# Two-layer gated linear attention on eight cores: the second layer cut along time into four early and four late units

## The chip, the cores and the metric

One Trainium2 chip, all 8 cores. Four batch elements times two halves of the frequency axis give eight independent cores; no core sends anything to another. The metric is device microseconds of the slowest core, the median of the runs. The kernel before has 187.54 us (three runs, 186.83 to 187.98).

## The reference, cut to what matters

The input x is (4, 32, 128, 64): batch, channel C, time T, frequency Q. Two layers have the same form. The first runs along frequency for each time line, the second along time for each frequency column, and causally:

```python
u = layernorm_over_channels(x)                    # mean and variance over C
f = unfold(u)                                     # each token: 2 neighbours x 32 channels = 64
q, k, v, r = f @ Wq, f @ Wk, f @ Wv, f @ Wr       # 4 heads of 32
gk = log_sigmoid(f @ Wg1 @ Wg2) / 32
g = softly_decayed_causal_attention(q, k, v, gk)  # 4 heads, scores q.k * exp(sum of gk between them)
o = g / rms(g) * gn * silu(r)
y = deconv(o @ Wo, two taps) + bias + x           # the input of the second layer
```

The second layer does the same with sequences of 127 tokens along time, one for each frequency column, and adds y at the end.

## The kernel before

**Tiling.** A core owns 32 frequency positions. Tokens stand in units of 512 columns (S). The first layer has 8 units g = 0 to 7, of 16 time lines each, in two halves kh = 0 to 15 (a line needs a window of 64 positions for its 32 queries). The second layer has 8 units g = 8 to 15, kh = 16 to 23: each holds 4 whole frequency columns of 128 time steps (TILES = 4).

**Steps of a unit**, with the tensor each one writes and its line: F, the unfolded tokens (DMAs of `load_group`, L298, or copies L396 and L563); on TensorE `project_z` (L805, L806), `project_v` (L815, L816), `project_q`, `project_k`, `project_r` (L821, L822), `sum_gate` (L852, L853: decay sums by a product with a triangle); on ScalarE `gate_exp`, `copy_v` (L408), `gate_log`, `decay_exp_q`, `decay_exp_k`, `exp_r`, `copy_r`, `sigmoid_log`, `square_o`, `log_ms`, `factor`; on VectorE `cap_gate`, `max_gate`, `split_gate_hi`, `decay_q` (L628), `decay_k` (L635), `mask_scores` (L643 for layer one, L649 for layer two), `cap_exp_r`, `out_r`, `factor_log`. The scores of the second layer are `scores1(g, x)` (L900): x picks two of the four heads, each head with its own 32 rows of the array; a call has 8 fp32 products with 128 keys as the stationary operand and 128 queries moving, and fills pAO with 1024 columns. `mask_scores` turns them into AT, half of them zeros above the diagonal. `attend1(g)` (L914) has 16 products, one for each column and head, each with its own 32 columns of the array. In the first layer `scores0` is L866 and `attend0` L885. `mean_square` is L923. An fp32 product shows as two weight loads and two products in the records.

**Ends of the layers.** Finished units (og) go through `head0` (L940) in pieces: units 0 to 3, 4 and 5, 6, 7. `store` adds the residual and writes Y (L695). `mean_x`, `center`, `square_x`, `var_x`, `log_x`, `exp_x`, `norm_x`, `split_hi`, `split_lo` normalise Y in chunks 4 to 7 into U1. A unit of the second layer holds all 128 time steps of its columns, so its first, unit 8, needs the last piece of the first layer. The second layer's end has piece 4 (units 8 to 11, `head1`, L960, `store` L709) and pieces 5 to 8 (a unit each, 8 products L953 and 4 additions L704 of 32 partitions each), followed by the stores of Z (L315).

**Order.** All orders are written out by hand, one list for each engine. VectorE, ScalarE and POOL run theirs strictly, SP issues `load_group` and `spread_q` in its own order, and every step waits on semaphores. `keep_clock` (L766), a helper for products that only keep TensorE busy, is defined and never called. POOL does `gate_lo` (L345) and `og` (L353).

## Time and profile before

| | |
|---|---|
| median of 3 runs | 187.54 us (186.83 to 187.98) |
| the profiled execution | 186.25 us |
| its slowest core's span | 184.5 us (all cores 181.6 to 184.5) |
| granted TensorE clock, mean | 0.962 on that core |
| TensorE busy | 158.7 us, 86% |
| VectorE busy | 151.4 us, 82% |
| ScalarE busy | 134.2 us, 73% |
| POOL busy | 50.5 us, 27% |

The profiled execution's time is 1.75 us more than its slowest core's span. A row of the timeline has start, length, engine, line, operation, output and inputs, and in brackets how long the engine stood idle before and what released it. PE is TensorE's products, PEld its weight loads, DVE VectorE, ACT ScalarE.

### The profile page before, as it was taken

What the parts mean: (1) busy time and instruction counts of PE and PEld (TensorE: products, weight loads), DVE (VectorE), ACT (ScalarE), POOL (GpSimd) and SP (SyncE); (2) the same over time, 40 slices, a digit from 0 to 9 for tenths busy, and PEclk for the clock granted to TensorE, in tenths of its full rate; (3) what the DMA queues carried; (4) which work ended last, traced back from release to release, by engine and by line L of the source; (5) the groups of instructions that cost most, each with busy time, mean ns of one, the idle gap of its engine ahead of it and who ended that gap; (6) DMA issues with size and microseconds to landing.
All of it is one profiled execution on the core that took longest, in us unless ns stands there. A gap on an engine that the chain in (4) does not pass through costs nothing. (4 is left out here: it accounts for less than half of the span.)

```text
span 184.5 us, 5873 instructions; the slowest of 8 cores (181.6 to 184.5 us)
## 1 busy us (share of the span) xinstructions
PE 158.7 (86%) x2264; PEld 112.0 (61%) x2264; DVE 151.4 (82%) x272; ACT 134.2 (73%) x257; POOL 50.5 (27%) x49
## 2 busy tenths in 40 slices
PE   1986989999779799999999828799999999999940
PEld 1655767777457668774775427576676666656620
DVE  1379799999958889998698954799989898777995
ACT  2289799998939499896669574879877766864750
POOL 7500042222405253445102200222052326112220
PEclk9998899999999999999999975999999999999995
DMA  5911413332153144300110011100010000001011
GB/s 131 236 66 34 79 28 65 72 54 36 46 89 68 46 64 125 91 21 11 50 32 4 2 21 52 32 16 24 22 32 21 7 4 0 5 5 57 0 31 29
DMA packets 21596, 8.34 MB, mean 45 GB/s; under 512 B 17280, under 2 KB 20448, under 8 KB 21568
## 3 DMA queue, kind: packets, MB, share of 16 engines
q1 hardware_dynamic: 20976, 7.27, 17.5%
q0 software_dynamic: 176, 0.35, 0.8%
q10 hardware_dynamic: 416, 0.35, 0.8%
q8 instruction: 18, 0.29, 0.7%
q14 instruction: 10, 0.08, 0.2%
HBM read 2.52 MB, written 0.52 MB: 16 GB/s over the span
## 5 line engine op out<-in xcount | busy, mean ns | idle before, releaser
L345 POOL TENSOR_TENSOR gate_lo<-gate,gate_hi 128x512 f16<-128x512 f32 x22 | 26.6, 1210 | 83.7 <-DVE gate_hi L607 83.7
L353 POOL TENSOR_TENSOR og<-o_r,fac 128x512 f32<-128x512 f32 x14 | 17.9, 1278 | 42.6 <-ACT fac L481 19.7
L649 DVE TENSOR_TENSOR AT<-pAO,CONST 128x1024 f32<-128x1024 f32 x16 | 19.5, 1220 | 3.6 <-PE pAO L900 3.3
L402 ACT ACTIVATE gexp<-pGV 128x512 f32<-128x512 f32 x24 | 14.5, 603 | 9.4 <-PE pGV L806 9.2
L805 PE MATMUL pGV<-Whi,F 128*128 128x128 f16 x96 | 14.4, 230 | 8.0 <-DVE F L563 4.7
L600 DVE SCALAR_TENSOR_TENSOR gate<-pGV,gln 128x512 f32<-128x512 f32 x24 | 16.5, 687 | 4.1 <-ACT gln L414 3.9
L900 PE MATMUL pAO<-QI,ki 32*128 32x128 f32 x256 | 18.6, 282 | 0.9 <-DVE AT L649 0.7
L643 DVE TENSOR_TENSOR AT<-pAO,CONST 128x1024 f32<-128x1024 f32 x16 | 19.3, 1217 | 0.0
L866 PE MATMUL pAO<-Qbd,ki 128*64 128x128 f32 x256 | 16.8, 278 | 2.7 <-DMA Qbd<-QI 2.6
L900 PEld LDWEIGHTS pAO<-QI,ki 32*128 32x128 f32 x256 | 15.6, 186 | 5.7 <-issue 3.9
L635 DVE TENSOR_TENSOR ki<-pQK,ek 128x512 f32<-128x512 f32 x24 | 16.4, 685 | 2.1 <-ACT ek L431 1.6
L805 PEld LDWEIGHTS pGV<-Whi,F 128*128 128x128 f16 x96 | 9.7, 102 | 13.1 <-issue 9.5
L414 ACT ACTIVATE gln<-gcap 128x512 f32<-128x512 f32 x24 | 15.2, 632 | 2.3 <-DVE gcap L593 2.2
L866 PEld LDWEIGHTS pAO<-Qbd,ki 128*64 128x64 f32 x256 | 13.7, 136 | 5.0 <-DMA Qbd<-QI 4.0
L821 PE MATMUL pQK<-F,Whi 128*128 128x512 f16 (+1 forms) x48 | 16.7, 351 | 0.0
L822 PE MATMUL pQK<-F,Wlo 128*128 128x512 f16 (+1 forms) x48 | 16.6, 349 | 0.0
L425 ACT ACTIVATE eq<-pC 128x256 f32<-128x256 f32 (+1 forms) x24 | 10.8, 450 | 6.8 <-PE pC L853 6.8
L593 DVE TENSOR_SCALAR gcap<-gexp 128x512 f32<-128x512 f32 x24 | 10.2, 427 | 5.9 <-ACT gexp L402 5.7
L815 PE MATMUL pGV<-Whi,F 128*128 128x128 f16 x96 | 14.1, 227 | 0.9 <-ACT v L408 0.9
L806 PE MATMUL pGV<-Wlo,F 128*128 128x128 f16 x96 | 14.5, 231 | 0.0
L408 ACT ACTIVATE v<-pGV 128x512 f32<-128x512 f32 x24 | 14.4, 599 | 0.0
L431 ACT ACTIVATE ek<-pC 128x512 f32<-128x512 f32 x24 | 14.3, 594 | 0.0
(135 smaller groups left out, 395.1 us busy)
## 6 DMA issues: line engine op xcount, KB each, us to landing
Qbd<-QI SPq DMA_DIRECT2D x64, 32.0 KB, 1.9
X<-in_x SPq DMA_DIRECT2D x4, 260.0 KB, 6.0
F<-U0hi SPq DMA_DIRECT2D x14, 64.0 KB, 2.4
F<-U0lo SPq DMA_DIRECT2D x14, 64.0 KB, 2.5
XRES<-in_xres SPq DMA_DIRECT2D x1, 512.0 KB, 4.3
F<-U1hi SPq DMA_DIRECT2D x14, 32.0 KB, 1.9
F<-U1lo SPq DMA_DIRECT2D x14, 32.0 KB, 1.9
Wraw<-in_proj ACTq DMA_DIRECT2D x1, 256.0 KB, 7.4
```

Source lines behind the costliest of these rows:

```text
L345: nc.gpsimd.tensor_tensor(gate_lo[kh % 2][:], gate[kh % 2][:], gate_hi[kh % 2][:], ALU.subtract).then_inc(gate_lo_ready, 1)
L353: nc.gpsimd.tensor_tensor(og[:, g % PG, :], o_r[g % 2][:], fac[:], ALU.mult).then_inc(og_ready, 1)
L414: nc.scalar.activation(gln[kh % 2][:], gcap[kh % 2][:], ACT.Ln, bias=1.0).then_inc(gln_ready, 1)
L600: nc.vector.scalar_tensor_tensor(gate[kh % 2][:], pGV[:, 0], -1.0 / UW, gln[kh % 2][:], ALU.mult, ALU.max).then_inc(gate_ready, 1)
L635: nc.vector.tensor_tensor(ki[kh % NK][:], pK, ek[kh % 2][:], ALU.mult).then_inc(ki_ready, 1)
L643: nc.vector.tensor_tensor(to[:].rearrange("p (a w q) -> p a w q", w=2, q=OWN), pA[:, x, :].rearrange("p (a q) -> p a q", q=OWN).unsqueeze( ...
L649: nc.vector.tensor_tensor(to[:].rearrange("p (a t) -> p a t", t=P), pA.rearrange("p x (j t) -> p (x j) t", t=P), mask1.unsqueeze(1).broadc ...
L805: nc.tensor.matmul(pGV[:, 0, j], tok, Whi[n][:, 0, :], start=True, stop=False)
L821: nc.tensor.matmul(to, Whi[n][:, m, :], moving, start=True, stop=False)
L822: return nc.tensor.matmul(to, Wlo[n][:, m, :], moving, start=False, stop=True)
L866: a = nc.tensor.matmul(pA[w * WIN:(w + 1) * WIN, x, j * H * OWN:(j + 1) * H * OWN], ki[kh % NK][:, line * WIN:(line + 1) * WIN], Qbd[g % 2 ...
L900: a = nc.tensor.matmul(pA[:, i, t], ki[kh % NK][r, t], QI[g % 2][r, t], start=True, stop=True)
```

## The change

The second layer is cut along time. Units 8 to 11 are early: 8 frequency columns and the first 64 positions of time each (a zero token and 63 tokens). Units 12 to 15 are late: the same columns and the last 64 tokens. An early unit has keys and queries of the same half; a late one has 64 queries and all 128 keys, 64 of them kept from the early unit in KI1 and v. The parts:

- `scores_early` has 32 products of 64 keys by 64 queries and one mask of 1024 columns; `scores_late` two calls of 16 products of 128 keys by 64 queries, with a mask each. There are 4 + 8 masks in the second layer and not 16.
- `attend_early` and `attend_late` have 32 products of 64 queries each. Between the two halves of the early ones stand new waits (`first_heads`, `first_lines`), since both write the same banks.
- Unit 8 needs only chunk 4 of the normalisation (the first 64 lines); chunks 5 to 7 feed the late units.
- `copy_v` of the second layer has two ACTIVATEs of 64 partitions, where it had one of 128. `keep_edges` and `copy_shared` are two small new copies on ScalarE.
- `head_late` adds four products of two columns to its eight; `residual_late` adds Y by eight products with a unit matrix; `store` of a late piece is one instruction on 128 partitions and 130 columns in place of four on 32 partitions.
- `load_group` of the second layer reads 8 pieces of 64 elements per partition, where it read one of 512.
- XRES is loaded from POOL's queue, no longer from SP's. All lists of all engines are written anew, those of the first layer too. There are no products that only keep TensorE busy, before or after.

The diff, cut to its core (the lists of ScalarE and VectorE and TensorE's list of the first layer are left out):

```diff
-CHUNKS1 = (((0, 1, 2, 3), (0, QL)), ((4, 5), (0, QL)), ((6, 7), (0, QL // 2)), ((6, 7), (QL // 2, QL)))
+CHUNKS1 = ((0, 1, 2, 3), (4, 5), (6,), (7,))
...
-        U1 = [sb(f"U1{a}", [P, QL * T + 2], F16) for a in ("hi", "lo")]
+        U1all, ULall = sb("U1", [P, 2, QL, PITCH], F16), sb("UL", [P, 2, QL, PITCH], F16)
+        U1, UL = ([t[:, a] for a in range(2)] for t in (U1all, ULall))
...
                         else:
-                            part, tokens = U1[a][C * b:C * b + C, sg * S + k:sg * S + k + S], F[g % NF][row:row + C, 0, :]
+                            count = LATE - HALF if g == G0 + NA else HALF
+                            part = (UL if sg else U1)[a][C * b:C * b + C, :, sg + k:sg + k + count]
+                            tokens = F[g % NF][row:row + C, 0, :].rearrange("p (q t) -> p q t", q=QL)[:, :, 0:count]
...
-            load_group(5); load_group(6); spread_q(6); spread_q(7); spread_q(8); load_group(7); spread_q(9)
-            sp.dma_start(XRES[:, :], xres).then_inc(xres_in, DMA)
-            spread_q(10); spread_q(11); spread_q(12); spread_q(13); spread_q(14); spread_q(15); load_group(8); load_group(9)
-            load_group(10); load_group(11); load_group(12); load_group(13); load_group(14); load_group(15); store_rows(4)
-            store_rows(5); store_rows(6); store_rows(7); store_rows(8)
+            load_group(5); load_group(6); spread_q(6); spread_q(7); load_group(7); spread_q(8); spread_q(9); spread_q(10)
+            spread_q(11); spread_q(12); spread_q(13); spread_q(14); spread_q(15)
+            sp.wait_ge(zeroed, 2)
+            load_group(8); load_group(9); load_group(10); load_group(11); load_group(12); load_group(13); load_group(14)
+            load_group(15); store_early(); store_late(0); store_late(1); store_late(2); store_late(3)
...
             def copy_v(kh):
                 act.wait_ge(v_done, kh + 1)
+                if kh >= KH0:
+                    b, late = (kh - KH0) % NA, (kh - KH0) // NA
+                    act.wait_ge(att_done, KH0 - NV + 2 * b + 2)
+                    for w in range(2):
+                        rows = slice(w * HALF, w * HALF + HALF)
+                        to = v[2 * b + (w ^ late)][rows]
+                        nc.scalar.activation(to[:, ::-1, :] if late else to, pGV[rows, 1], ACT.Copy, scale=1.0 / UW).then_inc(v_ready, 1)
+                    return
                 if kh >= NV:
...
+            def keep_edges():
+
+                act.wait_ge(og_ready, logs_before(G0 + NA))
+                nc.scalar.activation(ogE[:, :, ::-1], og[:].rearrange("p b (q t) -> p b q t", q=QL)[:, :, :, HALF - 1],
+                                     ACT.Copy).then_inc(edge_ready, 1)
...
             def decay_k(kh):
...
+                    b, late = (kh - KH0) % NA, (kh - KH0) // NA
+                    if kh == KH0 + 2:
+                        dve.wait_ge(a_done, KH0 - 2)
+                    blocks = KI1[b].rearrange("p (j a t) -> p j a t", a=4, t=HALF)
+                    to = blocks[:, ::-1, 2:0:-1, :] if late else blocks[:, :, 0:4:3, :]
+                    k, decay = (t.rearrange("p (j w t) -> p j w t", w=2, t=HALF) for t in (pK, ek[kh % 2][:]))
+                nc.vector.tensor_tensor(to, k, decay, ALU.mult).then_inc(ki_ready, 1)
...
+                    mask, w = (maskA, HALF) if g < G0 + NA else (maskB, 2 * HALF)
+                    nc.vector.tensor_tensor(to[:].rearrange("p (a t) -> p a t", t=w),
+                                            pA.rearrange("p x (j t) -> p (x j) t", t=w),
+                                            mask.unsqueeze(1).broadcast_to([P, 2 * S // w, w]), ALU.mult).then_inc(at_ready, 1)
...
                 else:
+                    last = nc.vector.tensor_scalar(ZB[:, p - HEADS0 - 1, :], pOut[p][:, 0:OUT_B], cols[1][:, 2:3], None, ALU.add)
...
+            def scores_early(g):
...
+                pe.wait_ge(qi_ready, kh + 1)
+                pe.wait_ge(ki_ready, kh + 1)
+                pe.wait_ge(at_ready, masks_before(g, 0))
+                for x in range(2):
+                    if x == 1:
+                        pe.wait_ge(first_heads, kh - KH0 + 1)
+                    for q in range(QL):
+                        w = q % 2
+                        for i in range(2):
+                            r = slice(DH * (2 * x + i), DH * (2 * x + i + 1))
+                            at = (x * TILES + q // 2) * HALF
+                            a = nc.tensor.matmul(pA[w * HALF:(w + 1) * HALF, i, at:at + HALF],
+                                                 keys[r, q, w * HALF:(w + 1) * HALF], QI[kh % 2][r, q * HALF:(q + 1) * HALF],
+                                                 start=True, stop=True)
+                    a.then_inc(a_done if x == 1 else first_heads, 1)
...
+            def scores_late(g, x):
...
+                keys = KI1[kh - KH0 - NA].rearrange("p (j w s) -> p j w s", w=2, s=2 * HALF)
...
+                pe.wait_ge(at_ready, masks_before(g, x))
                 for j in range(TILES):
-                    t = slice(j * P, (j + 1) * P)
-                    for i in range(2):
-                        r = slice(DH * (2 * x + i), DH * (2 * x + i + 1))
-                        a = nc.tensor.matmul(pA[:, i, t], ki[kh % NK][r, t], QI[g % 2][r, t], start=True, stop=True)
+                    for w in range(2):
+                        for i in range(2):
+                            r, at = slice(DH * (2 * x + i), DH * (2 * x + i + 1)), (2 * j + w) * HALF
+                            a = nc.tensor.matmul(pA[:, i, at:at + HALF], keys[r, TILES - 1 - j, 1 - w], QI[kh % 2][r, at:at + HALF],
+                                                 start=True, stop=True)
                 a.then_inc(a_done, 1)
 
...
+            def attend_early(g):
...
+                for w in range(2):
+                    if w == 1:
+                        pe.wait_ge(first_lines, b + 1)
+                    for j in range(TILES):
+                        for h in range(H):
+                            r, q = slice(DH * h, DH * h + DH), (2 * j + w) * HALF
+                            a0 = (h % 2 * 2 * TILES + h // 2 * TILES + j) * HALF
+                            o = nc.tensor.matmul(pO[r, q:q + HALF], v[2 * b + w][w * HALF:(w + 1) * HALF, j, r],
+                                                 AT[m // 2 % 2][m % 2][w * HALF:(w + 1) * HALF, a0:a0 + HALF], start=True, stop=True)
+                    o.then_inc(att_done if w == 1 else first_lines, 1)
...
+            def attend_late(g):
...
-                o.then_inc(att_done, 2)
+                    for w in range(2):
+                        for h in range(H):
+                            r, q = slice(DH * h, DH * h + DH), (2 * j + w) * HALF
+                            a0 = h % 2 * S + q
+                            o = nc.tensor.matmul(pO[r, q:q + HALF], v[2 * b + 1 - w][:, TILES - 1 - j, r],
+                                                 AT[m // 2 % 2][h // 2][:, a0:a0 + HALF], start=True, stop=True)
+                o.then_inc(att_done, 1)
...
+            def head_early(p):
...
+            def residual_late(p):
+
+                b = p - HEADS0 - 1
+                for j in range(TILES):
+                    for w in range(2):
+                        q = QL - 1 - 2 * j - w
+                        line = Y[C * b:C * b + C, q * T + HALF - 1:(q + 1) * T]
+                        nc.tensor.matmul(pOut[p][C * j:C * j + C, w * (HALF + 1):(w + 1) * (HALF + 1)], unit32[C * b:C * b + C, :],
+                                         line, start=w == 0, stop=False, skip_group_check=True)
+
+            def head_late(p):
...
+                pe.wait_ge(edge_ready, 1)
+                for j in range(TILES):
+                    o = pOut[p][C * j:C * j + C, 0:OUT_B].rearrange("p (q t) -> p q t", q=2)
+                    nc.tensor.matmul(o[:, :, 0], E[1][:, 1, :], ogE[:, b, 2 * j:2 * j + 2], start=False, stop=False, skip_group_check=True)
                 for k in range(KS):
+                    for j in range(TILES):
+                        o = pOut[p][C * j:C * j + C, 0:OUT_B].rearrange("p (q t) -> p q t", q=2)
+                        seqs = og[:, b, :].rearrange("p (q t) -> p q t", q=QL)[:, 2 * j:2 * j + 2, :]
+                        last = nc.tensor.matmul(o[:, :, k:k + HALF], E[1][:, k, :], seqs, start=False, stop=k == KS - 1, skip_group_check=True)
...
-            mean_x(5); head0(2); head0(3); var_x(5)
-            pe.wait_ge(y_ready, 4)
+            mean_x(5); head0(2); var_x(5)
+            pe.wait_ge(y_ready, 3)
             pe.wait_ge(xln_ready, 5)
-            mean_x(6)
-            pe.wait_ge(o_r_ready, 8)
-            mean_x(7); var_x(6)
+            mean_x(6); attend0(7, 0); var_x(6); attend0(7, 1)
             pe.wait_ge(w_ready[1], 1)
             pe.wait_ge(xln_ready, 7)
-            project_z(16); project_v(16); project_k(16); var_x(7); project_z(17); project_v(17)
+            project_z(16); project_v(16); project_k(16)
+            pe.wait_ge(msln_ready, 7)
+            mean_square(7); project_z(17); project_q(16)
             pe.wait_ge(tri_ready[1], 1)
             pe.wait_ge(msln_ready, 8)
-            sum_gate(16, 8); project_q(16); project_z(18); project_v(18); project_q(17); sum_gate(17, 8); scores1(8, 0)
-            project_k(17); project_z(19); project_r(8, 18); scores1(8, 1); project_q(18); project_v(19); sum_gate(18, 9)
+            sum_gate(16, 8); project_v(17); head0(3); project_z(18); project_q(17)
+            pe.wait_ge(y_ready, 4)
+            pe.wait_ge(o_r_ready, 8)
+            mean_x(7); sum_gate(17, 8); project_v(18); scores_early(8); project_r(8, 18); var_x(7); project_z(19)
+            project_v(19); project_k(17); project_q(18); sum_gate(18, 9)
             pe.wait_ge(xln_ready, 8)
-            attend1(8); scores1(9, 0); project_r(9, 19); project_k(18); project_z(20); mean_square(8); sum_gate(19, 10)
-            scores1(9, 1); project_q(19); project_v(20); project_k(19); project_z(21); project_r(10, 20); scores1(10, 0)
-            attend1(9); sum_gate(20, 11); scores1(10, 1); project_k(20); project_q(20); project_z(22); project_r(11, 21)
-            project_k(21); mean_square(9); project_v(21); scores1(11, 0); attend1(10); sum_gate(21, 12); project_q(21)
-            project_z(23); scores1(11, 1); project_r(12, 22); mean_square(10); scores1(12, 0); attend1(11); project_q(22)
-            project_v(22); sum_gate(22, 13); scores1(12, 1); mean_square(11); project_r(13, 23); project_k(22); attend1(12)
-            scores1(13, 0); project_q(23); project_k(23); sum_gate(23, 14); scores1(13, 1); mean_square(12); project_v(23)
-            project_r(14, 24); scores1(14, 0); attend1(13)
+            attend_early(8); scores_early(9); project_r(9, 19); project_k(18); mean_square(8); project_z(20); sum_gate(19, 10)
+            project_q(19); attend_early(9); scores_early(10); project_k(19); project_r(10, 20); project_z(21); project_q(20)
+            mean_square(9)
+            pe.wait_ge(tri_ready[2], 1)
+            sum_gate(20, 11); scores_early(11); attend_early(10); project_k(20); project_z(22); project_r(11, 21)
+            project_v(20); mean_square(10); project_q(21); scores_late(12, 0); attend_early(11); scores_late(12, 1)
+            sum_gate(21, 12); project_k(21); mean_square(11); project_v(21); project_z(23); project_r(12, 22); attend_late(12)
+            scores_late(13, 0); project_k(22); sum_gate(22, 13); project_v(22); project_q(22); mean_square(12)
+            project_r(13, 23); scores_late(13, 1)
             pe.wait_ge(gate_ready, 24)
-            head1(4); scores1(14, 1); mean_square(13)
+            head_early(4); attend_late(13); scores_late(14, 0); sum_gate(23, 14); project_v(23); project_q(23); project_k(23)
+            project_r(14, 24); scores_late(14, 1); mean_square(13)
             pe.wait_ge(r_raw_ready, 15)
-            project_r(15, 24); scores1(15, 0); attend1(14)
-            pe.wait_ge(v_ready, 24)
-            head1(5); scores1(15, 1); mean_square(14); attend1(15)
+            project_r(15, 24); scores_late(15, 0)
+            pe.wait_ge(v_ready, 32)
+            residual_late(5); attend_late(14); scores_late(15, 1)
             pe.wait_ge(y_ready, 5)
-            head1(6)
+            residual_late(6); mean_square(14); attend_late(15); head_late(5)
             pe.wait_ge(msln_ready, 15)
-            mean_square(15)
+            mean_square(15); head_late(6)
             pe.wait_ge(y_ready, 6)
-            head1(7); head1(8)
+            residual_late(7); residual_late(8); head_late(7); head_late(8)
 
```

## Rows read from the trace of the kernel before

**Rows 1.** The page: busy tenths of the span in 40 slices, and the granted clock.
```profile
PE   1986989999779799999999828799999999999940
DVE  1379799999958889998698954799989898777995
ACT  2289799998939499896669574879877766864750
PEclk9998899999999999999999975999999999999995
```

**Rows 2.** Windows: stretch and length, then busy PE, PEld, DVE, ACT, POOL; clock; DMA.
```profile
20.00:100.00 80.00, 74.82 (x1286) 55.30 (x1287) 71.12 (x125) 66.07 (x132) 25.51 (x21) 1.00 0.26 54
100.00:120.00 20.00, 14.69 (x156) 10.00 (x150) 13.74 (x29) 13.43 (x30) 2.44 (x2) 0.83 0.11 25
120.00:160.00 40.00, 38.54 (x518) 26.73 (x514) 35.66 (x55) 30.67 (x60) 11.21 (x9) 1.00 0.06 15
...
110.00:115.00 5.00, 4.25 (x31) 3.65 (x32) 2.24 (x4) 2.07 (x5) 0.00 (x0) 0.50 0.20 52
...
175.00:180.00 5.00, 2.64 (x51) 1.25 (x42) 4.73 (x11) 2.60 (x5) 1.26 (x1) 1.00 0.12 29
```

**Rows 3.** Timeline from the first piece's Y to the second layer's first product.
```profile
85.87 1.11 DVE L695 SCALAR_TENSOR_TENSOR Y<-pAO,cols,XRES 128x512 f32<-128x512 f32 x1
...
104.21 0.75 DVE L585 SCALAR_TENSOR_TENSOR U1lo<-xn,gb,U1hi 128x512 f16<-128x512 f32 x1
...
104.88 0.43 DVE L695 SCALAR_TENSOR_TENSOR Y<-pQK,cols,XRES 128x128 f32<-128x128 f32 x1
...
110.26 0.27 PE L805 MATMUL pGV<-Whi,F 128*128 128x128 f16 x1 [2.76 <-DVE F L563]
```

**Rows 4.** Groups by line and form: count, busy us, mean ns, idle before.
```profile
L649 DVE TENSOR_TENSOR AT<-pAO,CONST 128x1024 f32<-128x1024 f32 x16 | 19.5, 1220 | 3.6 <-PE pAO L900 3.3
...
L900 PEld LDWEIGHTS pAO<-QI,ki 32*128 32x128 f32 x256 | 15.6, 186 | 5.7 <-issue 3.9 <-DVE AT L649 0.6 <-DVE QI L628 0.4
...
L866 PEld LDWEIGHTS pAO<-Qbd,ki 128*64 128x64 f32 x256 | 13.7, 136 | 5.0 <-DMA Qbd<-QI 4.0 <-issue 0.4
...
L914 PEld LDWEIGHTS pAO<-AT,v 128*32 128x32 f32 x256 | 6.5, 109 | 2.4 <-DVE AT L649 1.7
...
L408 ACT ACTIVATE v<-pGV 128x512 f32<-128x512 f32 x24 | 14.4, 599 | 0.0
...
L396 ACT ACTIVATE F<-U0hi 32x512 f16<-32x512 f16 x4 | 2.5, 624 | 0.1
...
L528 DVE COPY Wraw<-pC 128x128 f32<-128x128 f32 x1 | 0.3, 291 | 1.6 <-PE pC L758 1.6
```

**Rows 5.** Timeline: calls of scores, attention and mean square.
```profile
95.51 1.97 PE L866 MATMUL pAO<-Qbd,ki 128*64 128x128 f32 x32
...
98.46 1.26 PE L885 MATMUL pAO<-AT,v 128*32 128x64 f32 x64
...
171.31 1.16 PE L900 MATMUL pAO<-QI,ki 32*128 32x128 f32 x16
...
172.40 0.30 PEld L923 LDWEIGHTS pQK<-osq,ones 128*128 128x128 f32 x2
...
173.92 1.08 PE L914 MATMUL pAO<-AT,v 128*32 128x128 f32 x32 [0.39 <-DVE AT L649]
```

**Rows 6.** Timeline of the end, on DVE and PE.
```profile
178.78 0.69 DVE L685 TENSOR_TENSOR og<-o_silu,fac_ln 128x512 f32<-128x512 f32 x1
179.51 1.43 DVE L704 SCALAR_TENSOR_TENSOR Z<-pGV,cols,Y 32x128 f32<-32x128 f32 x4
...
179.53 0.64 PE L953 MATMUL pQK<-og,E 128*32 128x127 f32 x16 [0.90 <-DVE og L685]
180.97 1.45 DVE L704 SCALAR_TENSOR_TENSOR Z<-pQK,cols,Y 32x128 f32<-32x128 f32 x4
```

**Rows 7.** DMA issues: count, KB each, median us to landing.
```profile
F<-U0hi SPq DMA_DIRECT2D x14, 64.0 KB, 2.4
...
F<-U1hi SPq DMA_DIRECT2D x14, 32.0 KB, 1.9
```

431 lines of the change are left out of this document (229 added, 202 removed).

## The prediction

> **What bounds the kernel now.** I read the busy tenths of the page first [rows 1]. TensorE shows 9 in nearly every slice of both layers, VectorE 8 or 9, ScalarE 7 to 9. Then the windows [rows 2]: in the first layer (20 to 100 us) PE is busy 74.8 of 80 us, VectorE 71.1, ScalarE 66.1; in the second (120 to 160) 38.5, 35.7 and 30.7 of 40. So no stage has one clear bound: three engines near 94%, 89% and 80% hand work to each other, and an edit counts by the share of time in which its engine ends the wait. Records of products overlap, so PE's 96% overstates its need.
>
> Two places are thin. Between 100 and 120 us PE is busy 14.7 of 20, and in 110 to 115 its granted clock is 0.50, the lower of its two levels (1.2 and not 2.4 GHz), after an idle stretch of 2.76 us [rows 2, 3]. Here unit 8 waits for the last piece of the first layer. The end is the other: from the last og, VectorE works alone on eight additions of 32 partitions [rows 6].
>
> **The transition: -5.5 us.** The idle time is 20 - 14.7 = 5.3 us. The half clock makes the 4.25 busy us of 110 to 115 about 2.1 longer than at full clock. Together 7.4 us are there to gain. The first 64 lines' Y is written at 85.87 and U1's first chunk at 104.21, though only a list's place made it late [rows 3]; the new unit 8 needs no more. But it doesn't start at once. In the new list of TensorE `project_z(16)` stands behind `log_x(6)`, so behind piece 6's Y (104.88 before), and shares the bank of that variance. Before, some 5.4 us lay between that Y and the first product at 110.26 [rows 3]; I give the new list 2 to 3 of these, and let the last attention and mean square of layer one fill PE there. Ends: -3 (only the idle stretch in front of L805 goes) and -7.4 (all). I take -5.5.
>
> **Late scores: +5 us.** A call now has 8 products with 128 keys loaded and 128 queries moving. Its 16 records take 1.16 us; less the last one's 0.28 that is 0.059 us a record, with two heads' rows side by side [rows 5]. The new call has 16 products, 32 records: 128 keys loaded as before, 64 queries moving. The columns streamed are the same, the loads double. What does a load cost? 109 ns with 32 columns, 136 with 64, 186 with 128 [rows 4]: 0.8 ns a column, 107 ns for 128. Two loads in a row take 0.30 us together, so they start 0.11 apart [rows 5]. With two rows of heads side by side, 32 loads need 32 x 0.11 / 2 = 1.8 us, with the last record 2.05. So loads become the bound of the call: +0.9 each, 8 calls, +7.2 us of PE. Low end 0 (loads hidden, 1.16 stays), high end +9.3 (a record keeps its 0.059 and the drain doubles too). PE ends most waits in a stage where it is this full, but not all: I count 0.7 of 7.2, +5.
>
> The Trainium skill has a rule against this form. TensorE: Matmul & The Clock Gate, The mechanism, says that a weight load runs beside a product in flight only when the two use different row groups. By it each row group would take 16 x (0.107 + 0.053) = 2.6 us, and the call about 2.85. The trace speaks against it: under that rule today's call would need 8 x (0.107 + 0.107) + 0.28 = 2.0 us, and it takes 1.16 [rows 5]. It stays a rival with a small chance.
>
> **Early units: -2 us together.** Four masks of 1.22 us go from VectorE, 4.9 us [rows 4]; VectorE is busy 89% and shares the bound, so I count a third, -1.5. Ends 0 and -4.9. Early scores: 64 columns loaded (0.05 us) and 64 moving, in four tiles of the array. L885, also 64 moving in four tiles, takes 1.26 us for 64 records, 0.0165 each [rows 5]; that makes 32 x 0.0165 + 0.22 = 0.75 us a half, and 1.1 if only two tiles run at once. Twice that and a wait between (0.1 to 0.2, estimated from the 0.22 in which such a product ends) is 1.7 for 2 x 1.16 = 2.3 before: -0.6. Attention: two halves of 0.75 and a wait, 1.6 for 1.08: +0.5. Both cancel within 0.5 us over four units; with the lower need of VectorE I keep -0.5. Sum -2.
>
> **Late attention: +0.5.** 32 products of 64 columns cost 1.26 where 16 of 128 cost 1.08 [rows 5]: 0.18 x 4 = 0.7, of it 0.5 on the path.
>
> **Heads and residual: +1.6.** Per late piece 8 residual products (16 records of some 65 columns, 0.4 to 0.8 us between the spacing of L885 and no overlap) and four tiny ones (0.2): about 0.8 x 4 = 3.2 us of PE. Half of it falls in the end, where PE is busy only 2.64 of 5 us [rows 2]: +1.6. Ends 0 and 3.2.
>
> **The end: -1.8.** After the last og at 179.47 come 1.43 and 1.45 us of L704 [rows 6]. The new `store` reads 130 columns on 128 partitions once; the nearest row is L528, 128 columns from PSUM in 0.29 [rows 4]. So the path is a head product of 0.64, now nearer 0.9 with its small ones, plus 0.3: 1.2 in place of 2.95. The eight additions ahead of it go too, but stand beside ScalarE's chain. Ends -1.0 and -2.8.
>
> **ScalarE: +0.6.** `copy_v` in two parts: 128x512 takes 0.60, 32x512 takes 0.62 [rows 4], so partitions buy nothing, and each of 8 calls costs 0.6 more, 4.8 us. ScalarE is busy 77% in 120 to 160 [rows 2]; idle time hides most, I count an eighth. If late units are PE-bound it is all hidden; if early ones have ScalarE as their fullest engine it costs up to 2.4.
>
> **Nothing:** the loads of F. Shorter pieces make 256 packets of 128 bytes per DMA. Layer one's loads have such pieces and land in 2.4 us instead of 1.9 [rows 7], units ahead of use; only unit 8's is exposed, +0.5, taken in the 5.5. SP issues them behind `spread_q(15)`, as before. XRES on POOL's queue is 512 KB, far from POOL's work. The strided `decay_k` writes as many elements. The missing dummy products change nothing: there were none. **The rewritten list of layer one:** -0.7, as its steps and durations are the same; ends -3 and +2, since 80 us at 94% on PE leave 5.2 idle [rows 2].
>
> **Sum.** -5.5 + 5 - 2 + 0.5 + 1.6 - 1.8 + 0.6 - 0.7 = -2.3 us, against the profiled execution's 186.25: 183.95. The median of the runs is 187.54, 0.7% above it; so 183.95 x 1.007 = 185.2 us.
>
> **The rivals.**
> A, loads are hidden: scores stay at 1.16, or PE has slack that the mask's relief opens. Then the +5 goes: 186.25 - 7.3 = 178.95, times 1.007 is 180.2. For it: two row groups already overlap loads with products. Against it: 186 ns a load.
> B, slower: the four late units become purely PE-bound. Per unit PE gains 1.8 (scores), 0.2 and 0.8, 2.8 us; four units 11.2, all of it on the path, and ScalarE's 0.6 and the waits in the early units take back the relief of the masks: -5.5 + 11.2 - 1.8 + 0.6 = +4.5, 190.75, times 1.007 is 192.0. The point from which it decides: the time comes out above before when more than 0.60 of those 11.2 us (6.7) stay on the path and the masks help nothing, or 0.84 (9.4) with the masks and the list as I count them; my sum has 7.1 there.
> C, the transition isn't filled: the chain from piece 6 to `log_x(6)` and a second half-clock stretch stay; only 2 us come back: 183.95 + 3.5 = 187.45, times 1.007 is 188.7. For it: the PSUM bank shared with that variance. Against it: in the new list the last scores and attention of layer one stand beside that chain.
> D, the skill's rule above: each call 0.8 us dearer than I count, 8 x 0.8 x 0.7 = +4.5, 188.45, so 189.8.
>
> **How the numbers follow.** A 0.22, mine 0.36, B 0.18, C 0.19, D 0.05. About 1% (1.9 us) is what a measurement of this kernel can tell from no change: bounds 185.7 and 189.4. Mine has its own range of 182 to 188, so 0.25 of its 0.36 is faster and the rest the same. Faster: 0.22 + 0.25 + a little of C, 0.49. Slower: B 0.16, C and D 0.09, 0.25. Same: 0.26. The range takes A with its transition at full and most of B: 178 to 191.5. The likeliest is 185.2.
>
> **What would show it.** The calls of `scores_late` at 2.0 to 2.1 us on PE (1.2: A; 2.8: D); weight loads 0.11 apart in each row group. Twelve masks of 1.22 us. First product of layer two at 104 to 107 us, beside `attend0(7)`, with no slice at half clock behind it (C: idle over 2 us ahead of it). PE busy at 97% or more in the late units, and VectorE under 80% there (B: PE's gaps are gone and the late units take 10 us each). `store` of the last pieces at 0.3 each, the span's end 3.5 to 4 us behind the last og, where it is 5.0 now. I am wrong in kind if the late units run at the pace of the early ones, or if ScalarE, with its split copies, ends most of VectorE's and PE's waits.

## The result, and the profile after

The changed kernel took 192.25 us in the median of six runs (190.4 to 196.73), the kernel before 187.48 beside it (186.83 to 187.98). The ratio is 1.0215, 95% interval 1.0178 to 1.0252: slower, clear of noise and by about 2%, where 185.2 us and a gain were forecast, and outside the range. A ratio leaves out executions that are slow as a whole (three of these six), a median takes all; this kernel's own times spread so much (190.4 to 196.73) that both are given below.

The profiled execution took 192.08 us, its slowest core 190.3. The page's slices, to be held against [rows 1]:

```profile
PE   1968989997969998699999869996999999999992
...
DVE  1379699998979999868999498996568566865773
...
PEclk9995799999999999999999999997599579999998
```

TensorE is now full to the end, VectorE falls to 4 to 8 in the second half of layer two. The clock's dip behind the middle (the transition) is gone, and two new ones stand at slices 28 to 29 and 32 to 33. PE shows a 6 in slice 28, where the first begins, and 9 in the other three. Windows of core 0, the slowest (length; busy PE, PEld, DVE, ACT, POOL; granted clock; DMA), to be held against [rows 2]:

```profile
100.00:120.00 20.00, 17.02 (x316) 12.05 (x316) 15.73 (x30) 16.60 (x34) 2.62 (x3) 1.00 0.17 29
120.00:160.00 40.00, 37.98 (x743) 26.91 (x741) 28.58 (x49) 28.55 (x57) 9.77 (x9) 0.83 0.09 15
...
132.00:140.00 8.00, 7.91 (x125) 4.77 (x125) 3.08 (x5) 4.42 (x8) 1.70 (x2) 0.62 0.12 18
148.00:156.00 8.00, 8.00 (x64) 5.86 (x64) 4.50 (x8) 3.57 (x7) 2.14 (x2) 0.57 0.00 0
```

In 148 to 156 us PE is busy 8.00 of 8 us, and the granted clock is 0.57 on average, so for most of it the lower of the two levels. Core 1 of the same execution has full clock there, and ends at 182.2 us. It makes 153 products where core 0 makes 64, in part because it is already further on in its list:

```profile
120.00:160.00 40.00, 38.35 (x817) 27.28 (x806) 31.26 (x51) 31.39 (x60) 11.23 (x9) 0.96 0.09 14
...
148.00:156.00 8.00, 8.00 (x153) 6.30 (x152) 4.81 (x8) 7.53 (x16) 2.02 (x2) 1.00 0.01 4
```

Where the two stretches begin is in core 0's timeline of PE (start, duration):

```profile
127.92 1.39 PE L1000 MATMUL pAO<-AT,v 64*32 64x64 f32 x64
129.24 1.12 PE L963 MATMUL pAO<-QI,Qbd 32*64 32x64 f32 x39
131.51 1.00 PE L963 MATMUL pAO<-QI,Qbd 32*64 32x64 f32 x25 [1.15 <-issue]
...
142.82 1.08 PE L1027 MATMUL pAO<-osq,ones 128*128 128x512 f32 x2
...
144.25 2.00 PE L980 MATMUL pAO<-QI,X 32*128 32x64 f32 x32
146.19 1.39 PE L1000 MATMUL pAO<-AT,v 64*32 64x64 f32 x64
147.58 3.08 PE L980 MATMUL pAO<-QI,X 32*128 32x64 f32 x32
...
152.28 1.91 PE L1027 MATMUL pAO<-osq,ones 128*128 128x512 f32 x2
```

`scores_late(12, 0)`, `attend_early(11)` and `scores_late(12, 1)` stand without a gap: 5.5 us in which no product uses more than 64 rows of the array. The third takes 3.08 us where the first took 2.00, and the mean square behind them 1.91 where it took 1.08.

The first stretch begins otherwise. The clock falls at 131.2 us, behind `attend_early(9)` and 39 of the 64 records of `scores_early(10)`, in 1.15 us for which PE stands idle in the middle of that call, with nothing named that it waited for. The traces of the changed kernel (three executions, 24 cores) keep the two kinds apart. 21 cores have a stretch that begins at 141 to 149 us, and in the 4.5 us ahead of it PE was idle for 0.1 us. 17 have one that begins at 121 to 133 us, and there PE was idle for 0.35 to 1.6 us of the 4.5; the halt in `scores_early(10)` stands on all 24 cores, 0.65 to 1.70 us long. So the change has two places at which the clock falls, and only the later one has PE full ahead of it.

The groups of core 1, to be held against [rows 4, 5]:

```profile
L712 DVE TENSOR_TENSOR AT<-pAO,CONST 128x1024 f32<-128x1024 f32 x12 | 14.7, 1222 | 5.9 <-PE pAO L980 5.7 <-PE pAO L963 0.2
...
L444 ACT ACTIVATE v<-pGV 64x512 f32<-64x512 f32 x16 | 9.4, 588 | 0.5 <-PE pGV L875 0.3
L980 PE MATMUL pAO<-QI,X 32*128 32x64 f32 x128 | 8.0, 273 | 0.0
L980 PE MATMUL pAO<-QI,Qbd 32*128 32x64 f32 x128 | 8.0, 273 | 0.0
L980 PEld LDWEIGHTS pAO<-QI,X 32*128 32x128 f32 x128 | 7.5, 187 | 1.1 <-issue 0.8 <-DVE AT L712 0.2
```

Eight calls in 16.0 us, 2.00 each, and VectorE's masks wait 5.7 us for them. The end, on core 1, to be held against [rows 6]:

```profile
177.76 0.69 DVE L750 TENSOR_TENSOR og<-o_silu,fac_ln 128x512 f32<-128x512 f32 x1
...
178.60 0.62 PE L1082 MATMUL pQK<-og,E 128*32 128x128 f32 x16
179.29 0.35 DVE L770 TENSOR_SCALAR ZB<-pQK,cols 128x130 f32<-128x130 f32 x1 [0.56 <-PE pQK L1082]
```

The last og ends at 178.45, the span at 182.2: 3.75 us, 5.0 before. And the first product of layer two on core 1, which stood at 110.26 [rows 3]:

```profile
104.27 0.65 PE L944 MATMUL pAO<-AT,v 128*32 128x64 f32 x32
104.85 0.23 PE L864 MATMUL pGV<-Whi,F 128*128 128x128 f16 x1
```

**A clock of the units.** ScalarE squares o once per unit, so these rows date units 8, 11, 12 and 15. Core 0 of before (span 184.5):

```profile
126.41 0.60 ACT L462 ACTIVATE osq<-pAO 128x512 f32<-128x512 f32 x1
...
150.93 0.60 ACT L462 ACTIVATE osq<-pAO 128x512 f32<-128x512 f32 x1
...
156.57 0.60 ACT L462 ACTIVATE osq<-pAO 128x512 f32<-128x512 f32 x1 [0.80 <-PE pAO L914]
...
175.07 0.60 ACT L462 ACTIVATE osq<-pAO 128x512 f32<-128x512 f32 x1
```

Core 0 of the changed kernel in another execution, `a_again` below, with full clock throughout layer two (span 182.9):

```profile
121.86 0.58 ACT L502 ACTIVATE osq<-pAO 128x512 f32<-128x512 f32 x1
...
143.42 0.60 ACT L502 ACTIVATE osq<-pAO 128x512 f32<-128x512 f32 x1 [0.70 <-PE pAO L1000]
...
150.01 0.62 ACT L502 ACTIVATE osq<-pAO 128x512 f32<-128x512 f32 x1
...
174.81 0.59 ACT L502 ACTIVATE osq<-pAO 128x512 f32<-128x512 f32 x1
```

Core 0 of the execution profiled first, the one of the windows above (span 190.3):

```profile
123.24 0.58 ACT L502 ACTIVATE osq<-pAO 128x512 f32<-128x512 f32 x1
...
147.64 0.60 ACT L502 ACTIVATE osq<-pAO 128x512 f32<-128x512 f32 x1 [0.69 <-PE pAO L1000]
...
157.50 0.62 ACT L502 ACTIVATE osq<-pAO 128x512 f32<-128x512 f32 x1
...
182.30 0.59 ACT L502 ACTIVATE osq<-pAO 128x512 f32<-128x512 f32 x1
```

At full clock the changed kernel is 4.5 us ahead at unit 8 and 7.5 at unit 11, gives 7.2 back by unit 15 (31.4 us for 24.1), and ends 1.6 us ahead. But core 0 is the slowest of before. Against the average of its eight cores (squares at 125.3, 149.6 and 173.8 us, end at 183.2) the changed kernel is 3.5 us ahead at unit 8 and 6.2 at unit 11, 1.0 behind at unit 15, and ends 0.3 ahead. The slow core loses another 7.4: 1.4 ahead of unit 8 (already there at unit 7's square, which differs by 2 us between the cores of before too), 2.8 between units 8 and 11, 3.3 between 11 and 12.

### The profile page after: what moved, and what is told of

Its sections match the earlier page's. It is cut to its first block, busy times and chain, and to the rows that moved or that the text cites. A ratio compares the mean times of both kernels' runs of the same rounds, so it can differ in the third digit from the quotient of the medians.

```text
span 190.3 us, 7087 instructions; the slowest of 8 cores (182.2 to 190.3 us)
## 1 busy us (share of the span) xinstructions
PE 168.7 (89%) x2872; PEld 119.8 (63%) x2872; DVE 145.8 (77%) x257; ACT 138.3 (73%) x267; POOL 51.4 (27%) x49
## 4 chain that ended last, share of the span: by engine, by line
PE 49%; SPq 18%; ACT 10%; issue 8%; DVE 7%; DMA 6%; DVEq 0%; ACTq 0%
SPq L336 12%; PE pAO L980 9%; SPq L326 6%; PE pAO L1027 5%; DMA Qbd<-QI 4%; PE pAO L1000 3%; PE pQK L880 3%; PE pAO L963 2%; PE pAO L925 2%; PE pQK L881 2%; PE pAO L1018 2%; PE pGV L864 2%; DMA X<-in_x 2%; PE pC L880 2%; PE pAO L1044 1%
## 5 line engine op out<-in xcount | busy, mean ns | idle before, releaser
L925 PE MATMUL pAO<-Qbd,ki 128*64 128x128 f32 x256 | 17.8, 279 | 2.9 <-DMA Qbd<-QI 1.6
L712 DVE TENSOR_TENSOR AT<-pAO,CONST 128x1024 f32<-128x1024 f32 x12 | 14.7, 1221 | 7.5 <-PE pAO L980 5.7
L705 DVE TENSOR_TENSOR AT<-pAO,CONST 128x1024 f32<-128x1024 f32 x16 | 19.4, 1214 | 0.0
L864 PE MATMUL pGV<-Whi,F 128*128 128x128 f16 x96 | 14.1, 227 | 6.0 <-DMA F<-U0lo 2.7
L502 ACT ACTIVATE osq<-pAO 128x512 f32<-128x512 f32 x16 | 9.6, 599 | 8.7 <-PE pAO L1018 4.6
L911 PE MATMUL pC<-tri,gate_hi 128*128 128x128 f16 x96 | 14.1, 227 | 0.6 <-DVE gate_lo L665 0.3
L1027 PE MATMUL pAO<-osq,ones 128*128 128x512 f32 x24 | 14.5, 690 | 0.0
L644 DVE TENSOR_SCALAR gcap<-gexp 128x512 f32<-128x512 f32 x24 | 11.1, 461 | 4.3 <-ACT gexp L434 4.2
L477 ACT ACTIVATE er<-pC 128x512 f32<-128x512 f32 x16 | 9.6, 600 | 6.6 <-PE pC L881 6.5
L679 DVE TENSOR_TENSOR QI<-pQK,eq 128x256 f32<-128x256 f32 (+1 forms) x24 | 12.1, 503 | 2.9 <-ACT eq L465 2.6
L912 PE MATMUL pC<-tri,gate_lo 128*128 128x128 f16 x96 | 14.1, 227 | 0.0
```

What stands on the lines that cost most here:

```text
L705: nc.vector.tensor_tensor(to[:].rearrange("p (a w q) -> p a w q", w=2, q=OWN), pA[:, x, :].rearrange("p (a q) -> p a q", q=OWN).unsqueeze( ...
L864: nc.tensor.matmul(pGV[:, 0, j], tok, Whi[n][:, 0, :], start=True, stop=False)
L925: a = nc.tensor.matmul(pA[w * WIN:(w + 1) * WIN, x, j * H * OWN:(j + 1) * H * OWN], ki[kh % NK][:, line * WIN:(line + 1) * WIN], Qbd[g % 2 ...
L1027: nc.tensor.matmul(p_ms(g), ones32[:], osq[:], start=True, stop=True).then_inc(ms_done, 1)
```

## The experiments

Two theories: **L**, the late units are bound by TensorE's work, the 128-column loads above all, and half clock is a by-product; **G**, the stretches at half clock make the loss, and what brings them is the row of narrow products. Each group of runs had the kernel before beside it on the same chip, and ratios are to that.

**First four.** `a_again` is the changed kernel. `a_halves` splits the keys of a late score product, so that it loads 64 columns and four tiles of the array work at once:

```
-   for i in range(2):
-       a = matmul(pA[:, i, at:at + HALF], keys[r, TILES - 1 - j, 1 - w], ...)
+   for m in range(2):
+       for i in range(2):
+           a = matmul(pA[m * HALF:(m + 1) * HALF, i, at:at + HALF],
+                      keys[r, TILES - 1 - j, 1 - w, m * HALF:(m + 1) * HALF], ...)
```

`a_dummies` puts one product on the whole array, of no use to the result, ahead of every scores and attention call, 20 in all:

```
+   keep_clock(1, pA[:, 0])   # scores_early, scores_late
+   keep_clock(1, pO)         # attend_early, attend_late
```

`a_both` does both.

> The changed kernel unaltered, beside the others on the same chip. Theory G (clock gate): the late units are bound by TensorE, and in the second layer the granted clock falls to 0.5 for one or two stretches of 3 to 7 us on each core although PE's records show it 95% busy or more; cores with more such time are longer, by about 0.8 us for each us of it (core 0 of the profile after has 13.7 us of it and 190.3 us, core 1 has 3.4 us and 182.2). Theory L (loads alone): the loss is the 0.9 us that each of the eight scores_late calls costs more, and the clock is the same as before. Both expect about 191 us. G expects half-clock stretches behind 120 us on most cores, L none.

> scores_late with 32 products of 64 keys by 64 queries in four tiles of the array, in place of 16 products of 128 keys. If the bound of a call are its weight loads in two row groups (2.0 us a call), four tiles side by side give 64 records x 0.0165 + 0.22 = 1.3 us a call, 0.7 x 8 = 5.6 us less of TensorE. L expects 191 - 5 = 186 us. G expects less than that, about 188 to 190: TensorE is freed, but the small products do as little for the clock as before, and more idle time may bring more half clock.

> One full-array fp32 product (two records, 0.21 us together) ahead of each scores_early, each of the two calls of scores_late, each attend_early and attend_late: 20 of them, +4.3 us of TensorE where it is the bound. L expects +4, 195 us. G: if the dummies hold the clock, the half-clock stretches behind 120 us go (about 7 to 10 us of them, worth 6 to 8 us), 187 to 189 us; if they don't hold it, 195.

> Both edits. L expects 186 + 4 = 190 us. G expects that with the freed TensorE the dummies cost little and the clock stays at 1.00 behind 120 us: 183 to 185 us, faster than before.

Measured, with before at 186.17: `a_again` 189.98, ratio 1.0217 (1.0147 to 1.0288). `a_halves` 188.97, 1.0156 (1.0105 to 1.0207), a ratio that rests on one execution. `a_dummies` 199.06 (195.58 to 199.91); a ratio would count only the 195.58, which is 5 to 6 us above `a_again` and so about what its 4.3 us of products cost, L's 195 and not G's 187 to 189. The dips stayed (clock 0.91 to 0.97 over 120 to 175 us on all eight cores), so G's hope in them fell. `a_both` 187.0, 0.9978 (0.9947 to 1.0009): with the halves under them the same 20 products cost nothing net. Neither theory in its plain form foretold that pair.

**Order instead of products.** `b_order` keeps the halves and makes six turns in TensorE's list, so that a projection or gate sum stands between attention and scores. Two of them:

```
-   scores_early(11); attend_early(10); project_k(20)
+   scores_early(11); project_k(20); attend_early(10)
-   scores_late(12, 0); attend_early(11); scores_late(12, 1); sum_gate(21, 12); project_k(21)
+   scores_late(12, 0); project_k(21); attend_early(11); sum_gate(21, 12); scores_late(12, 1)
```

The other three kernels have halves and extra products: `b_early_d` one in each early call (8), `b_late_d` one in each late call (12), `b_more` two in each early and one in each late (28, some 6.0 us).

> On the version with halved late scores: no product is added, but the second layer's list of TensorE is turned at six places so that a full-array product (project_k or sum_gate) stands between an attention call and the scores call that followed it directly. G, in the form that runs of narrow products (32 or 64 rows of the array) bring the clock down: fewer and shorter half-clock stretches behind 120 us than with the halved scores alone (there 0 to 13.6 us a core), 186 us or less where the halved scores alone had 188. If only waits of TensorE bring it down, or the order is worth nothing, 188 as before.

> Halved late scores, and dummy products only in the four early units (8 of them, +1.7 us of TensorE). The stretches that begin at 127 to 131 us, behind attend_early(9) and scores_early(10), should go; those at 145 and 170 us stay. G expects about 187; that the dummies do nothing: 189 or more.

> Halved late scores, and dummy products only in the four late units (12 of them, +2.6 us of TensorE). The stretches at 145 and 170 us should go, that at 127 to 131 stays. G expects about 187; that the dummies do nothing: 190.

> Halved late scores, two dummies at each place of the early units and one at each of the late ones (28 products, +6.0 us of TensorE against 4.3 in the run with one everywhere, which took 186 to 187 us). If the clock is what is left to win, no stretch behind 120 us stays on any core and the spread of the cores goes: 185 us. If one dummy already did all that dummies can do, 188.

Measured, before at 187.03: `b_order` 186.25, 0.9949 (0.9903 to 0.9995); `b_early_d` 188.36, 1.012 (1.0039 to 1.020); `b_late_d` 188.58, 1.0107 (1.0044 to 1.017); `b_more` 187.84, 0.9991 (0.9947 to 1.0035). Extra products in the early or in the late units alone thus fell short of G's 187. With 28 of them the clock over 120 to 175 us is 0.99 or 1.00 on all eight cores of the profile; the clock can be bought, but its price eats the gain. Order gives at least as much (0.9949, the intervals overlap) without their price.

**Each cause alone.** `c_orderonly` has the six turns without the halves. `c_order2` has halves and a seventh turn, `scores_early(10)` behind `project_r(10, 20)`. `c_less` leaves out half of the late score products (`for w in range(1)`: of every tile the second half of the queries, so half of the late scores aren't computed). `c_masks` makes each early mask twice, which gives VectorE back what the change took.

> The changed kernel (1.0217 of before) with the six turns of TensorE's list alone, scores_late as it is with its 128-column loads. G (half clock): the halves and the turns add up; the turns took 0.0207 of the ratio from the version with halves, so here they take as much: ratio 1.001, about 187.5 us, at most two cores with a half-clock stretch between 125 and 175 us. L (loads bind the late units): the calls of scores_late stay at 2.0 us and with them most of the loss: ratio 1.012 or more, 189.5 us, whatever the clock does.

> Halves and the six turns, with a seventh: scores_early(10) behind project_r(10, 20), since TensorE still waits 0.6 us between the halves of scores_early(10), and the one core with a half-clock stretch near 132 us has it behind that wait. G: the stretch goes from the cores that had it, ratio 0.990, 185.3 us; no core below 0.965 of granted clock. L, or any theory in which the wait's place does not matter: ratio as with six turns, 0.995 +- 0.003.

> The changed kernel with half of the products of scores_late left out (those of the second half of each tile's queries, so half of the late scores are not computed): a call goes from 2.0 to about 1.1 us, 8 calls, 7.2 us of TensorE less. L, late units purely PE-bound: the whole 7.2 us comes off, 190.0 to 182.8, ratio 0.983. The prediction's share of 0.7: 5 us off, 185.0, ratio 0.994. G: the narrow work is shorter but stands in the same places, so the half-clock stretches of 3.4 us behind it stay on half of the cores, and less than 4 us come off: 186.5, ratio 1.002.

> The changed kernel with the mask of each early unit made twice (same values), which gives VectorE back the 4 x 1.22 = 4.9 us that the change took from it, in the early units. The prediction counted a third of them on the path: +1.5 us, ratio 1.030. If VectorE shares no bound behind the transition (TensorE and its clock alone set the time): +0 to 0.5 us, ratio 1.022 to 1.024. If the early units were VectorE-bound: +4 or more, ratio 1.043.

Measured, before at 186.94: `c_orderonly` 190.75, 1.0171 (1.0108 to 1.0234); `c_order2` 183.75, **0.9792** (0.9731 to 0.9852); `c_less` 183.72, 0.9842 (0.9788 to 0.9896); `c_masks` 192.27, 1.0301 (1.0263 to 1.034). `c_orderonly` met L's number and missed G's, `c_order2` gained more than either had said. `c_less` is L's number too: 0.0375 of the ratio less than `a_again`, 7.0 us, for 8 x (2.00 - 1.11) = 7.1 us of PE less. Its calls on core 5:

```profile
146.68 1.11 PE L980 MATMUL pAO<-QI,X 32*128 32x64 f32 x16
```

That reads as if all of this PE time were on the path. But `c_less` also has shorter stretches: one of over 4 us on 4 of 8 traced cores, where the changed kernel has one on 16 of 24. Between cores with the same stretches (a single short one near 130 us, or near 144), unit 15's square comes 5.5 to 5.8 us earlier behind unit 7's: 0.8 of the 7.1, not far from the 0.7 of the forecast, and the rest of the 7.0 is clock. `c_masks` cost 1.6 us by its ratio, the forecast's 1.5. Squares of units 7, 8 and 9 on its core 1:

```profile
105.19 0.60 ACT L503 ACTIVATE osq<-pAO 128x512 f32<-128x512 f32 x1
...
121.91 0.58 ACT L503 ACTIVATE osq<-pAO 128x512 f32<-128x512 f32 x1
...
129.14 0.58 ACT L503 ACTIVATE osq<-pAO 128x512 f32<-128x512 f32 x1
```

Unit 8 takes 16.72 us, 15.46 in `a_again` (from 106.40 to 121.86); unit 9 takes 7.23 for 6.13. The first two extra masks of 1.22 us are there nearly in full. The late units swallow nothing: from unit 12's square to unit 15's it is 24.8 us on every traced core of both kernels. Between cores with the same stretches, unit 15's square comes 3.3 to 3.9 us later behind unit 7's. So most of the 4.9 us of masks is on the path, and that the ratio shows only 1.6 is the clock again: 2 of 8 traced cores of `c_masks` have a stretch of over 4 us, 16 of 24 of the changed kernel. That it equals the forecast's third is luck.

**The two by two on one chip.** The turns alone had given nothing, the halves alone a little, both together 4%. That could be the chips.

> The changed kernel once more, as the corner of a 2 x 2 on one chip: ratio 1.022 of before, 190 to 192 us, half-clock stretches between 125 and 155 us on at least six cores. By neither theory does this run differ from the earlier ones.

> Four-tile scores_late alone. Measured before: 1.0156. G (half clock decides, over the slowest core): stretches stay on most cores, ratio 1.014 to 1.018, so 0.6% of the 2.2% back. L (TensorE's work decides): a call costs 1.2 us and not 2.0, 6.4 us less, and with c_less, where 7.2 us less brought 3.8%, the ratio should be 1.022 - 0.034 = 0.988.

> The seven turns of TensorE's list alone, the calls of scores_late at 2.0 us. G with an interaction: some core keeps a stretch, and the late units stay TensorE-bound, ratio 1.010 to 1.015. If the effects add, turns alone are worth what they are on top of halves, 1.0156 to 0.979: 3.6%, so ratio 0.985.

> Halves and seven turns, the same file as c_order2, on another chip: ratio 0.979 +- 0.006 if the gain is the kernel's; over 0.99 if it was the chip's. Interaction: its gain over d_again is over twice the sum of the gains of d_halves and d_turns7; additive: equal to the sum within 0.8%.

Measured, before at 186.37: `d_again` 191.01, 1.0197 (1.0131 to 1.0262); `d_halves` 187.22, 0.9893 (0.9844 to 0.9942); `d_turns7` 190.61, 1.0173 (1.0096 to 1.025); `d_both7` 183.39, **0.9826** (0.9773 to 0.9879). By the rule set down beforehand this is additive: 3.0 and 0.2 against 3.7%. `d_halves` came out at L's number, not at G's. Medians of all executions look otherwise, 3.8 and 0.4 against 7.6 us, but nine of the thirteen of `d_halves` are among those that a ratio leaves out. The same file had 1.0156 as `a_halves` and 0.9893 here, so a comparison between groups of runs, as of `b_order` with `a_halves`, can be off by more than the effect that it is after; `c_order2` and `d_both7`, one file too, differ by 0.3%. What the turns do is seen better core by core, since the time is that of the slowest of eight. All executions of each form, by the span and mean granted clock that every core shows:

| form | cores | mean span | cores at clock 0.978 or more | their mean span | mean of the slowest of 8 | the same, executions that a ratio counts |
|---|---|---|---|---|---|---|
| changed | 144 | 186.8 | 8% | 182.8 | 190.2 | 188.7 |
| turns (6 or 7) | 88 | 184.8 | 35% | 182.4 | 188.7 | 188.0 |
| halves | 136 | 181.8 | 23% | 179.3 | 185.7 | 183.3 |
| halves, 7 turns | 96 | 179.0 | 36% | 178.7 | 181.9 | 181.2 |
| before | 568 | 183.5 | 3% | 182.1 | 185.8 | 184.7 |

(Before has its half clock in the transition, where PE stood idle for want of data.) In all forms a core is at half clock for 3 to 10 us near the start (the fourth and fifth slice of the page above), which alone gives a mean of about 0.98; so the fourth column is only roughly the share of cores with no stretch elsewhere. The traces of two or three executions of each form give it directly, for stretches behind 100 us and ahead of the end:

| form | cores traced | without a stretch | their mean span | half clock, mean of all cores |
|---|---|---|---|---|
| changed | 24 | 1 | 182.9 | 8.4 us |
| turns (6 or 7) | 16 | 9 | 183.2 | 2.6 us |
| halves | 16 | 4 | 179.5 | 5.5 us |
| halves, 7 turns | 16 | 8 | 178.8 | 2.3 us |

The turns leave an undisturbed core as it was and make many more cores undisturbed: G's part. The halves take 3.5 us from an undisturbed core, L's part, and also free some cores. But one disturbed core in eight is enough for a late end (7 of 16 cores with turns still have a stretch, up to 10 us), which is why the turns alone gave so little. On top of the halves they gave more, 2.1 us of the slowest core for 0.7 alone (last column of the first table); whether that is an interaction or the scatter of few executions, these runs don't settle. Windows 120 to 160, core 0, of `d_again` and of `d_turns7`:

```profile
120.00:160.00 40.00, 37.97 (x745) 27.35 (x736) 28.43 (x49) 29.97 (x58) 10.06 (x8) 0.87 0.10 15
```

```profile
120.00:160.00 40.00, 39.22 (x866) 27.01 (x863) 33.87 (x57) 32.84 (x66) 11.71 (x10) 1.00 0.10 15
```

121 more products in the same 40 us, and VectorE busy for 5.4 us more.

The halves brought 3.5 us where they take 8 x (2.00 - 1.16) = 6.7 from PE, while `c_less` kept 5.5 to 5.8 of its 7.1. Core 0 of `d_both7` shows a part of the difference:

```profile
161.66 1.08 PE L1020 MATMUL pAO<-AT,v 128*32 128x64 f32 x58
...
163.92 0.31 PE L1020 MATMUL pAO<-AT,v 128*32 128x64 f32 x6 [1.18 <-issue]
```

A call of 64 products halts for 1.18 us before its last six, with no engine named as what it waited for. The versions with halves have one or two such halts that the changed kernel lacks in its 2.00 us calls (core 1 of `a_halves`: 1.3 us ahead of L1020 and 0.7 ahead of L981). The changed kernel has its own in `scores_early(10)`, shown above; with the turns that one is 1.1 us or less. What makes them was not tried, but they stand where the clock still falls: on the 32 traced cores with halves PE was idle for at least 0.26 us of the 4.5 ahead of each stretch, and all nine stretches that are left with halves and seven turns begin within 4.5 us of such a halt, of 0.9 to 1.5 us. Other cores have as long a halt and keep full clock.

**ScalarE behind the transition.** Unit 8 came 4.5 us earlier than on core 0 of before, 3.5 earlier than on its average core, where the forecast had over 6. In 105 to 120 us ScalarE of the changed kernel is busy 14.75 of 15 us on core 1, so it was the suspect. `e_one_only` copies v of an early half-piece once, on 128 partitions, and POOL fills the second place; `e_one` does the same on halves and seven turns:

```
-   for w in range(2):
-       nc.scalar.activation(v[2 * b + w][rows], pGV[rows, 1], ACT.Copy, ...)
+   nc.scalar.activation(v[2 * b][:], pGV[:, 1], ACT.Copy, ...)
+   nc.gpsimd.tensor_copy(v[2 * b + 1][:], v[2 * b][:]) 
```

> The changed kernel with one 128-partition ScalarE copy of v in each early half-piece instead of two of 64 partitions, the second place filled by POOL from the first (four copies of 1.2 to 1.3 us on an engine that is idle there). ScalarE loses 3 x 0.6 = 1.8 us before unit 8's square and 2.4 us in all. S (ScalarE sets the pace behind the transition): unit 8's square of o at 119.5 to 120 us of the span where it was 121.4 to 122.5, and the time 1.8 to 2.4 us lower, ratio 1.009. T (TensorE or VectorE sets it, as the forecast had it): square at 121 to 122.5, gain under 0.6 us, ratio 1.017 to 1.022.

> The same on the version with four-tile late scores and seven turns, which stood at 0.979 and 0.983 of before. S: 2 us lower, ratio 0.970, 181.3 us. T: ratio 0.981 as it was.

Measured, before at 186.24: `e_one_only` 190.89, 1.0214 (1.0161 to 1.0267), unit 8's square at 120.5 to 123.1 us over the cores; `e_one` 183.76, 0.9804 (0.9745 to 0.9862). Nothing came back. Core 1, windows 105 to 120, of the changed kernel and of `e_one_only`:

```profile
105.00:120.00 15.00, 12.88 (x258) 9.32 (x256) 12.99 (x26) 14.75 (x33) 2.33 (x2) 1.00 0.15 27
```

```profile
105.00:120.00 15.00, 13.16 (x273) 9.50 (x274) 13.28 (x26) 13.01 (x29) 3.49 (x4) 1.00 0.16 27
```

ScalarE has 1.7 us less to do, and unit 8 takes as long (15.6 us behind unit 7's square, 15.5 before the edit). The theory fell; an engine at 98% was not the bound. `c_masks` shows that VectorE's masks are on that path.

## Why the prediction was wrong

**The step that failed** is one the sum doesn't have. The forecast read the granted clock of 1.00 in 120 to 160 us [rows 2], gave the half clock a price in the transition alone (2.1 us, with a second stretch only in rival C), and then put TensorE's work of layer two at durations of full clock. The change puts narrow products side by side for 5.5 us, and on 21 of 24 traced cores the clock falls there with PE full; on 17 it also falls about the early units, with a halt of PE. On the slowest core of the profile that is 6.1 us (2.8 and 3.3); over the 144 cores the mean span is 4.0 us above that of an undisturbed one, and the slowest of eight 7.4 above (5.9 in the executions that the ratio counts). The words that "the missing dummy products change nothing: there were none" were true of the products and blind to what the new order does.

Without it the sum was not right either, though it looks so: an undisturbed core takes 182.8 us, and -2.3 from the 184.5 of before gives 182.2. But 184.5 is the slowest core of before. Its average core takes 183.0 to 183.5 us, so the gain without the clock is 0.2 to 0.7 us and not 2.3. Term by term (where two numbers stand, against core 0 of before and against its average core):

- Transition -5.5, list -0.7, early units -2, a half of ScalarE's: -7.9 to unit 11, measured -7.5 and -6.2. First product at 104.85, forecast 104 to 107, with no half clock behind it. The miss is in the transition, list included: -4.5 and -3.5 to unit 8. From unit 8 to 11 it was -3.0 and -2.7, more than forecast.
- Masks -1.5: `c_masks` says 1.6 by its ratio, but 3.3 to 3.9 between cores with the same stretches. A third of the 4.9 us was too little.
- Late scores +5: the call was right (2.05, measured 2.00), and its share on the path near: `c_less` shows 0.8 between cores with the same stretches, +5.8 by the forecast's 7.2.
- Late units together: +7.2 from unit 11 to 15, forecast about +6.3 (5, 0.5 and half of the heads' 1.6). That leaves about 1.4 for the attention, the heads and the ScalarE copies of the late units.
- End -1.8, with half of the heads' +1.6 a net -1.0: 9.4 us behind the last square before, 8.1 now, -1.3; behind the last og -1.25.
- ScalarE +0.6: hidden, as `e_one_only` shows for the early units.

**The rivals.** B's time, 192.0, was met within 0.3 us, but by luck: it had half of the mechanism, that the late units are bound by TensorE (24.8 us from unit 12 to 15 on every traced core) and the masks wait for it. The late units cost 7.2 us and not its 11.2, and the rest of the way to 192 is the clock. A fell with the call at 2.00, C with the first product at 104.85. D fell too: by the rule that it took from the Trainium skill (TensorE: Matmul & The Clock Gate, The mechanism) a call would take 2.85 us, and all eight take 2.00 (273 ns of it the last record). A row group then has (2.00 - 0.27) / 16 = 0.108 us for a load and a product, which is the spacing of two loads alone [rows 5], so loads and products of one row group do overlap here.

## What to carry to other kernels

When a change makes products narrower, price TensorE at both clocks: look what stands next to what in its list, and put wide products between narrow calls, which cost nothing here (an undisturbed core takes as long). A time that is the slowest of eight cores shows the benefit of such an order only once nearly no core is hit; read the clock and span of each core before a median is called "no change". Price an edit between cores with the same clock, and against the average core of before rather than its slowest: both the 7.0 us of `c_less` and the 1.6 of `c_masks` had the clock in them. Where one engine is at 100% in a stage (the masks waiting for it), its terms count nearly in full, 0.8 here; halves and seven turns took the changed kernel from 1.02 to 0.979 and 0.983 of before, the best version found.

## What the runs showed of the hardware that was not expected

- The granted clock halved (0.57 and 0.62 over 8 us) while the records show TensorE busy 8.00 and 7.91 of these 8 us. What it ran ahead of the second stretch were fp32 products on 32 or 64 rows of the array, with 0.1 us idle in 4.5; ahead of the first, such products and a halt of 1.15 us. Which of their properties matters (rows, width of the load, number) was not separated: with the turns such a stretch stays on 6 of 16 cores, with the halves on none.
- Products on the whole array did not bring the clock back by themselves: 20 of them gave 0.91 to 0.97 with the 128-column loads, and 0.94 to 1.00 with the halves. Why the form of the late scores matters here stays open.
- A call of 64 small products can halt for 0.3 to 2.0 us in its middle with nothing named as the cause, at the same record on core after core (behind the 58th of 64 in `attend_late(14)` with halves).
